# Sixteen batches, not eight, to one directly fetched step in both edge passes of a two-layer graph network

**Profile.** The page is one execution under the profiler, slowest core; times in us unless marked ns, Lnnn a source line. Parts: engine busy times, 40 slices in busy tenths (PEclk is TensorE's granted clock), DMA queues, the critical chain, the costliest instruction groups (busy, mean ns, idle before and its releaser), DMA issues.

```text
span 4762.7 us, 31560 instructions
## 1 busy us (share of the span) xinstructions
PE 493.4 (10%) x2379; PEld 344.4 (7%) x2379; DVE 2764.3 (58%) x4388; ACT 2157.4 (45%) x2237; POOL 3386.0 (71%) x3586
## 2 busy tenths in 40 slices
PE   3620000000000000000189100000000000000007
PEld 2410000000000000000067000000000000000004
DVE  7837999999999999999778222222222222222223
ACT  3414545554545555555367444444444444444432
POOL 4677777777777777777554677777777777777766
PEclk9665555555555555555599555555555555555558
DMA  9996666666666666666455333333333333333334
GB/s 354 383 370 206 219 216 218 219 219 213 217 218 219 218 219 219 219 212 225 141 120 124 91 102 106 106 107 107 106 106 106 107 106 107 106 107 106 106 99 140
DMA packets 244282, 819.95 MB, mean 172 GB/s; under 512 B 70089, under 2 KB 103029, under 8 KB 193906
## 3 DMA queue, kind: packets, MB, share of 16 engines
q1 hardware_dynamic: 87088, 462.32, 25.7%
q0 software_dynamic: 142272, 342.22, 25.7%
q10 hardware_dynamic: 14722, 13.70, 0.9%
HBM read 455.00 MB, written 354.21 MB: 170 GB/s over the span
## 4 chain that ended last, share of the span: by engine, by line
POOL 56%; issue 25%; DMA 9%; PE 5%; DVE 3%; ACT 1%; SPq 0%; POOLq 0%; ACTq 0%; DVEq 0%
POOL arena L698 56%; DMA q_edges<-arena 6%; PE ps L1372 2%; PE ps L1361 2%; DMA arena<-kv_tab,idx 1%; DMA arena<-states,node_idx 1%; ACT ps L1108 1%; DMA arena<-h_tab,idx 0%; PE ps L1393 0%; DVE arena L1810 0%; DVE arena L1739 0%; DVE ps L1687 0%; POOL q_edges L702 0%; ACT arena L1196 0%; PE ps L1352 0%
## 5 line engine op out<-in xcount | busy, mean ns | idle before, releaser
L698 POOL DMA_INDIRECT arena<-h_tab,idx x1556 | 1469.5, 944 | 503.3 <-issue 483.9
L698 POOL DMA_INDIRECT arena<-kv_tab,idx x1556 | 1472.4, 946 | 485.0 <-issue 480.7
L1986 DVE SCALAR_TENSOR_TENSOR ps<-arena,keep,ps 128x128 f32<-128x128 f32 x97 | 42.5, 438 | 1457.3 <-ACT ps L1247 1457.3
L1247 ACT COPY ps<-arena 128x2048 f32<-128x2048 f32 x97 | 348.0, 3588 | 910.3 <-DMA arena<-h_tab,idx 910.3
L1142 ACT COPY arena<-arena 128x1024 f32<-128x1024 f32 x196 | 376.0, 1918 | 549.6 <-DVE arena L1810 549.6
L1687 DVE TENSOR_TENSOR_SCAN ps<-arena,ps 128x256 f32<-128x256 f32 (+2 forms) x584 | 501.7, 859 | 0.1
L1254 ACT COPY arena<-arena 128x1024 f32<-128x1024 f32 x196 | 379.1, 1934 | 212.4 <-DVE arena L1994 210.8
L1810 DVE TENSOR_TENSOR_SCAN arena<-arena,ps 128x1024 f32<-128x1024 f32 x196 | 442.9, 2260 | 0.1
L1994 DVE TENSOR_TENSOR_SCAN arena<-arena,ps 128x1024 f32<-128x1024 f32 x194 | 433.0, 2274 | 10.3 <-DVE ps L1986 0.5
L1108 ACT COPY ps<-arena 128x1024 f32<-128x1024 f32 x196 | 363.4, 1887 | 10.0 <-DMA arena<-q_edges 4.0
L1739 DVE TENSOR_TENSOR arena<-arena,ps 128x1024 f32<-128x1024 f32 x196 | 230.4, 1217 | 145.6 <-DMA arena<-kv_tab,idx 140.1
(11 more groups left out here) (252 smaller groups left out, 2397.8 us busy)
## 6 DMA issues: line engine op xcount, KB each, us to landing
states<-arena SPq DMA_DIRECT2D x98, 1152.0 KB, 4.8
q_edges<-arena SPq DMA_DIRECT2D x98, 1024.0 KB
arena<-q_edges SPq DMA_DIRECT2D x98, 1024.0 KB, 5.4
states<-arena SPq DMA_DIRECT2D x98, 1024.0 KB, 4.1
arena<-kv_tab,idx POOLq DMA_INDIRECT x1556, 3.2
arena<-h_tab,idx POOLq DMA_INDIRECT x1556, 2.5
arena<-kv_tab SPq DMA_DIRECT2D x1536, 1.0 KB
arena<-h_tab SPq DMA_DIRECT2D x1536, 0.5 KB
```

The costliest lines, as they stand in the source:

```text
L698: pool.indirect_dma_start(to, None, tab, bass.IndirectOffsetOnAxis(ap=at, axis=0)).then_inc(done, 16)
L1247: nc.scalar.copy(rows_now, rows[k].rearrange("p b f -> p f b")).then_inc(rows_turned, 1)
```

**Old kernel.**

| what | value |
|---|---|
| time, median of 3 runs | 4768.08 us (4764.93 to 4770.17) |
| the profiled execution | 4764.62 us, span 4762.7 us |
| POOL busy | 3386.0 us, 71% of the span |
| VectorE (DVE) busy | 2764.3 us, 58% |
| ScalarE (ACT) busy | 2157.4 us, 45% |
| chain of waits, by engine | POOL 56%, issue 25%, DMA 9%, PE 5%, DVE 3% |
| busy share of the 16 DMA engines, pass B / pass D | about 0.65 / 0.34 |

**Reference program.**

```python
# layer 0, on h = relu(layernorm(x))
q, k, v = (LN(h) @ Wq + bq), (LN(h) @ Wk + bk), (LN(h) @ Wv + bv)        # 8 heads of 16
e = sum(q[d_all] * k[s_all], -1) / sqrt(16)           # s_all, d_all: edges and self loops
p = exp(e - segment_max(e, d_all)[d_all])
agg = segment_sum(p / z[d_all] * v[s_all], d_all)     # z = segment_sum(p, d_all)
x = h + agg @ Wo + bo
x0 = x_in + x + gelu(LN(x) @ W1 + bf1) @ W2 + bf2
# layer 1, on h = relu(layernorm(x0))
neigh = segment_sum(h[src], dst)
out = x0 + relu(((1 + eps) * h + neigh) @ W1 + b1) @ W2 + b2
```

**Change tried.** A new constant `SLOTS` = 16 takes the place of eight: the loops hold sixteen batches, SP fetches one step's 128 rows in sixteen batches (nine rows in most of them), and POOL issues all 16 gathers in fifteen batches of sixteen. The waits are renumbered.

```diff
-OCTETS = BATCHES // 8
-DIRECT_AT = 9 * B + B - 1
-ROWS_B = (0, 8) + (20,) * 6
-ROWS_D = (19, 19) + (18,) * 5 + (0,)
+SLOTS = 16
+ROUNDS = BATCHES // SLOTS
+DIRECT_AT = (SLOTS + 1) * B + B - 1
+ROWS_B = (0, 2) + (9,) * 14
+ROWS_D = (9,) * 14 + (2, 0)
...
-        def octets(eng, slot):
-            for r in range(8):
+        def rounds(eng, slot):
+            for r in range(SLOTS):
                 slot(0, r, True)
-            with eng.Fori(1, OCTETS) as o:
-                for r in range(8):
+            with eng.Fori(1, ROUNDS) as o:
+                for r in range(SLOTS):
                     slot(o, r, False)
             for r in range(2):
-                slot(OCTETS, r, False)
+                slot(ROUNDS, r, False)
...
             def slot_b(o, r, first):          # SP, POOL; slot_d of SP, POOL and ACT alike
-                n, k = o * 8 + r, r % 2
+                n, k = o * SLOTS + r, r % 2
...
             def slot_d(o, r, first):          # SP
-                if r == 7:
+                if r == SLOTS - 1:
                     sp.wait_ge(direct_h_in, o * 16 * P + 16 * P)
...
             def slot_d(o, r, first):          # ACT
-                act.wait_ge(rows_in[k], o * (4 * BW - 16 * k) + r // 2 * BW + BW)
+                act.wait_ge(rows_in[k], o * (SLOTS // 2 * BW - 16 * k) + r // 2 * BW + BW)
...
-                dve.wait_ge(kv_in[k], n // 2 * BW + BW - 16 * k * (n // 8) - (16 * BH if last_batch(n) else 0))
-                if n % 8 == 1 and n > 8:
-                    dve.wait_ge(direct_set, n // 8 * 16)
+                dve.wait_ge(kv_in[k], n // 2 * BW + BW - 16 * k * (n // SLOTS) - (16 * BH if last_batch(n) else 0))
+                if n % SLOTS == 1 and n > SLOTS:
+                    dve.wait_ge(direct_set, n // SLOTS * 16)
```

More of the change, by code:

```diff
@@ L56 @@
 EREST = E - EFULL * STEPS
-OCTETS = BATCHES // 8
-DIRECT_AT = 9 * B + B - 1
-ROWS_B = (0, 8) + (20,) * 6
-ROWS_D = (19, 19) + (18,) * 5 + (0,)
-assert BATCHES == 8 * OCTETS + 2 and sum(ROWS_B) == P and sum(ROWS_D) == P
+SLOTS = 16
[3 more added lines that the diff above has]
+ROWS_D = (9,) * 14 + (2, 0)
+assert BATCHES == SLOTS * ROUNDS + 2 and len(ROWS_B) == SLOTS and len(ROWS_D) == SLOTS and sum(ROWS_B) == P and sum(ROWS_D) == P
 BPAIRS = BATCHES // 2
@@ L158, in build @@
         last_tab = dram("last_tab", [NP + 1, 1], I32)
-        direct_tab = dram("direct_tab", [OCTETS, P], I32)
+        direct_tab = dram("direct_tab", [ROUNDS, P], I32)
         def by_group(tab, g):
@@ L323, in build @@
         disorder = cA.take(1).bitcast(I32)
-        direct_cols = cA.take(OCTETS)
+        direct_cols = cA.take(ROUNDS)
         direct_rows = cA.take(P).bitcast(I32)
@@ L569, in _ @@
             sp.wait_ge(prep, PREP_LIST)
-            sp.dma_start(direct_tab, direct_rows[0:OCTETS, :]).then_inc(direct_listed, 16)
+            sp.dma_start(direct_tab, direct_rows[0:ROUNDS, :]).then_inc(direct_listed, 16)
             q_rows = by_step(q_edges)
@@ L603, in slot_b @@
                     sp.dma_start(qb[1 - k], q_rows[:, bass.ds(n * B + B, B), :]).then_inc(q_in[1 - k], 16)
-                filling = not (isinstance(o, int) and o == OCTETS)
+                filling = not (isinstance(o, int) and o == ROUNDS)
                 numbers = row_numbers(o, ROWS_B, r) if filling else []
@@ L619, in _ @@
             sp.wait_ge(direct_listed, 16)
-            octets(sp, slot_b)
+            rounds(sp, slot_b)
             def group_c(i, first):
@@ L656, in slot_d @@
                 if r == 0 and not first and filling:
-                    sp.wait_ge(direct_set, (OCTETS + o) * 16)
+                    sp.wait_ge(direct_set, (ROUNDS + o) * 16)
                     settle(sp)
                 fetch(direct_h, h2_tab, numbers, sum(ROWS_D[0:r]), direct_h_in)
-                if r == 7:
+                if r == SLOTS - 1:
                     sp.wait_ge(direct_h_in, o * 16 * P + 16 * P)
@@ L666, in _ @@
                 sp.wait_ge(h2_stored[k], 16 * PAIRS)
-            octets(sp, slot_d)
+            rounds(sp, slot_d)
             def store_out(i):
@@ L946, in slot_b @@
                     gather(kvb[k][:, b, :], kv_tab, idx[k][:, b:b + 1], aside_in if last_batch(n) and b < BH else kv_in[k])
-            octets(pool, slot_b)
+            rounds(pool, slot_b)
             for k in range(2):
@@ L1006, in slot_d @@
                     gather(rows[k][:, b, :], h2_tab, idx[k][:, b:b + 1], rows_in[k])
-            octets(pool, slot_d)
+            rounds(pool, slot_d)
             for k in range(2):
@@ L1234, in slot_d @@
             def slot_d(o, r, first):
-                n, k = o * 8 + r, r % 2
-                act.wait_ge(rows_in[k], o * (4 * BW - 16 * k) + r // 2 * BW + BW)
+                n, k = o * SLOTS + r, r % 2
+                act.wait_ge(rows_in[k], o * (SLOTS // 2 * BW - 16 * k) + r // 2 * BW + BW)
                 if r == 1 and not first:
-                    act.wait_ge(direct_set, (OCTETS + o) * 16)
+                    act.wait_ge(direct_set, (ROUNDS + o) * 16)
                 act.wait_ge(sum_s, n * 2 + 1)
@@ L1250, in slot_d @@
                 if not (first and r < 2):
-                    act.wait_ge(sums_out[k], o * 64 + r // 2 * 16)
+                    act.wait_ge(sums_out[k], o * (SLOTS // 2 * 16) + r // 2 * 16)
                 for half in range(2):
@@ L1256, in slot_d @@
                 done.then_inc(sums_set, 1)
-            octets(act, slot_d)
+            rounds(act, slot_d)
             act.wait_ge(carry1_ps, 1)
@@ L1326, in _ @@
             pe.wait_ge(prep, PREP_COLUMNS)
-            nc.tensor.matmul(ps[0:OCTETS, 5, 0:P], direct_cols, ident[:], start=True, stop=True).then_inc(direct_ps, 1)
+            nc.tensor.matmul(ps[0:ROUNDS, 5, 0:P], direct_cols, ident[:], start=True, stop=True).then_inc(direct_ps, 1)
             pe.wait_ge(chunk_s, 1)
@@ L1628, in _ @@
             step(nc.vector.tensor_scalar(same_pen[:], same_dst[:], -1.0, BIG, ALU.add, ALU.mult))
-            step(nc.vector.tensor_copy(direct_cols, src_all[:, DIRECT_AT:STEPS:8 * B]))
+            step(nc.vector.tensor_copy(direct_cols, src_all[:, DIRECT_AT:STEPS:SLOTS * B]))
             assert steps[0] == PREP_COLUMNS
             dve.wait_ge(direct_ps, 1)
-            step(nc.vector.tensor_copy(direct_rows[0:OCTETS, :], ps[0:OCTETS, 5, 0:P]))
+            step(nc.vector.tensor_copy(direct_rows[0:ROUNDS, :], ps[0:ROUNDS, 5, 0:P]))
             assert steps[0] == PREP_LIST
```

**Forecast.** The prediction took POOL's back-to-back gather issue to bound both edge passes: twelve more gathers at 1.25 us add 15.0 us to 4768.08, with nothing for fetches, loops or longer pauses, giving 4783.0 us, range 4777.5 to 4788.0 us.

**Effect.** New time over old: 1.006, so slower.

The changed kernel takes 4794.85 us (median of 8 runs, 4791.1 to 4796.77), the kernel before 4765.27 us beside it: 29.6 us more, a ratio of 1.006 with a 95% interval of 1.0049 to 1.0071.

What follows compares the result with a forecast made beforehand.

Steps and rivals of the forecast that it cites:

- POOL's issue binds both edge passes: Passes B and D: POOL issues gathers back to back, about 1.25 us each; twelve more gathers add 15.0 us.
- SyncE's row fetches lie beside the path: Each edge pass: removing 768 row fetches of SyncE saves nothing, since POOL's pace does not hang on them.
- the longer pauses do not belong to the turn of the loop: POOL's pauses come 139.6 to 140.9 us apart, 127 gathers take 159 us; so not put down to the loop's turn.
- pauses of 1.1 and 2.35 us on POOL: POOL's longer pauses, 1.1 to 2.35 us, were taken to stay as they are, adding nothing to the forecast.
- The strongest way to an unchanged time: POOL's longer pauses belong to the loop and halve: 15.5 of 31.0 us saved, 4767.6 us; chance within 0.2% 0.11.

**Why the prediction was right in direction and half the size.**

The main cause: POOL starts a gather every 1.25 us, and once in seven batches (112 steps) it stands still for longer, in a short pause (0.5 to 0.8 us over the usual) or in a long one (1.7 to 2.1 us). With half as many directly fetched steps, POOL issues 12 gathers more, and 12 of these pauses turn from short to long (counted: 6 in pass D, and 6 in pass B, where long ones went from 1 to 7 of the 12 after 600 us). Each counts 1.25 us: 12 x 1.25 + 12 x 1.25 = 30 us, and 29.6 us were measured. In the trace of pass D, long pauses went from 2 to 8 of 13, and with no direct step at all they were 13 of 13, at 57.3 us over the kernel before.

- That POOL's issue binds both edge passes, so that each gather added costs its full 1.25 us, was right. POOL's busy time in gathers grew by 5.7 and 5.6 us for six gathers in each pass, and from the first gather of a pass to its last it took 14.7 us longer in both.
- That SyncE's row fetches lie beside the path was right. With all gathers issued by POOL the kernel took 4818.3 us without any row fetch and 4817.2 us with all of them.
- That the longer pauses do not belong to the turn of the loop was right, read from their spacing. With sixteen-batch loops alone, and a direct step in every eighth batch as before, the kernel took 1.0002 times the time before.
- The step that failed: the prediction saw pauses of 1.1 and 2.35 us on POOL and left them as they are, a term of the sum put at nothing. It measured 15 us: counted over the usual 1.25 us from one start to the next, the pauses grew from 10.0 to 17.3 us in pass D and from 10.7 to 18.4 us in pass B after 600 us. The prediction ruled out one cause, the loop, and took that for constancy. The change altered them through the number of gathers in between: a stretch of seven batches with a gather missing ends in a short pause, one with all its 112 gathers in a long one. With one gather left out in every seven batches, and nothing fetched for it, all pauses of pass D were short, and 28 gathers less than with all 1568 in each pass gave 67.7 us, 2.4 us for each.
- The strongest way to an unchanged time was that the longer pauses belong to the loop's turns and halve with them. It did not happen: their number stayed at 13 in pass D and 12 in pass B after 600 us, and their total grew. It was also priced too high: the 31.0 us of "issue" beyond 0.30 us for each gather hold only 20.7 us of such pauses.

The rows for it were there before the change: in pass B the pauses stood 139.6 or 140.9 us apart. 139.6 us are 111 gathers and a short pause, and 140.9 us are the same with a long one. That a gap comes every seven batches, where directly fetched steps come every eight batches, puts the one long pause among them in the one stretch in which no such step falls.

What in the chip makes the pause is argued, not shown. POOL pauses once it has issued 113 gathers, counted from the first one of the batch in which the last pause fell. It goes on 1.78 to 1.80 us after the last gather of the batch before the present one has landed, in each of the 88 pauses whose landing is on record. That these gathers land 2.4 to 2.7 us after their start in pass D and 2.7 to 2.8 us in pass B is why the pause ends about 3.1 and 3.3 us after the first gather of its batch. That looks like a store of issued gathers which is full after 113 and gets cleared up to the present batch, once all before it has landed. What the 1.8 us are, and why the clearing goes by batches, stays open: between two batches POOL both waits and changes the semaphore that its gathers signal, and these were not taken apart. No run had batches of other than sixteen steps, so it isn't shown either whether the seven batches between two pauses follow from the 113 gathers.

The Trainium skill bears on this in three places. DMA: Bandwidth & Descriptors ("SWDGE vs HWDGE vs iDMA") says that GpSimd appends descriptors to rings in SBUF, 16 partitions for reading and 16 for writing, which the DMA engines drain; by the same page ("Terms") a descriptor has 16 B, and ("The descriptor swizzle") one transfer of 1 MiB to 128 partitions takes 9 read and 9 write descriptors per engine. SBUF — State Buffer ("SBUF size: 192, 224, or 256?") sets 16 KiB of each partition aside for these rings. If a gather takes 9 as well and each of the 16 engines has one partition's 16 KiB for its ring, neither of which the pages say, a ring holds an estimated 16384 / 16 / 9 = 113.8 gathers. The trace agrees with that number: POOL pauses after 113. What GpSimd does at a full ring, and how long it takes, these sections do not say; no run here shows the ring itself.

**What to carry to other kernels.**

A regular pause under "issue" on the binding engine is a term of the sum: find its period in instructions and in program structure, see what its two lengths go with, and ask whether the change moves either. Handing one gather to another queue in every stretch between two such pauses is worth more here (2.5 us) than a second one in the same stretch (1.25 us, and the 0.5 to 0.8 us that are left of the pause): 28 gathers less gave 67.7 us with one left out in every seven batches, and 57.2 us with two left out in every fourteen, though part of that difference is in the gathers' own busy time and is not explained. A kernel that leaves steps out, and so works on stale rows, is a cheap way to price an engine's issue.

**What the runs showed of the hardware.**

- POOL's indirect DMAs of 128 rows start every 1.25 us (0.945 us busy, 0.30 us between), with 1 KB and with 0.5 KB rows alike, and with or without SyncE's 1536 row fetches in the same pass.
- About every 112 gathers a pause is added. In pass D it is 0.57 us where one gather is missing since the last pause, 1.81 us where none is, and none at all where two or five are missing; in pass B the first two are 0.8 and 2.05 us. POOL waits for no semaphore there: the program has none between the gathers of one batch.
- The pause ends 1.78 to 1.80 us after the last gather of the batch before has landed, whether it is short or long (88 pauses, from seven traces).
